# Seven gated-input panels of each pass computed as seven products of four matmuls

## The edit

Panels 15, 17, 19, 21, 23, 25 and 27 of each pass are made of seven products. The 1,024 inputs are split into two halves of four k, the outputs into w1 and w2, the tokens into their two halves, so that a panel is a 2 x 2 by 2 x 2 block product; each of the seven products is four matmuls. `x_sums` makes four sums of `xn` once in a pass (into B0, free behind the out-projection), `w_sums` four sums of each such panel's weights (into B1). The products rotate through PSUM banks 0 to 3. ScalarE copies the first product to `row(0)`, VectorE adds the others up in f32 rows, and Silu and the gating product read these rows.

```diff
+SP = (15, 17, 19, 21, 23, 25, 27)
+SP_ORDER = ("P1", "P2", "P6", "P5", "P7", "P4", "P3")
...
+        def product_panel(p, m):
+            n = len(SP) * p + SP.index(m)
+            li = ring_of_panel(m)
+            tensor.wait_ge(d_w[li % 8], ring_count(p, li))
+            tensor.wait_ge(v_hh, 64 * p + 2 * (m - 2) + 2)
+            tensor.wait_ge(v_xs, p + 1)
+            pan = wslot(li % 8)
+            for q, which in enumerate(SP_ORDER):
+                if which == "P6":
+                    tensor.wait_ge(v_ws, n + 1)
+                elif which == "P7":
+                    tensor.wait_ge(a_snap, n + 1)
+                elif which == "P4":
+                    tensor.wait_ge(v_sc11, n + 1)
+                elif which == "P3":
+                    tensor.wait_ge(v_su2, n + 1)
+                left = {"P1": pan[:, 0:512], "P2": pan[:, 512:1024], "P6": wsum(2), "P5": wsum(1), "P7": wsum(3),
+                        "P4": pan[:, 1536:2048], "P3": wsum(4)}[which]
+                for k in range(4):
+                    right = {"P1": xn(k, 0), "P2": xn(4 + k, 0), "P3": xn(4 + k, 1)}.get(which)
+                    if right is None:
+                        i = {"P6": 2, "P5": 1, "P7": 3, "P4": 4}[which]
+                        right = xsum(i)[:, k * 512:(k + 1) * 512]
+                    ins = tensor.matmul(bk[q % 4][:, :], left[:, k * 128:(k + 1) * 128], right, start=(k == 0), stop=(k == 3))
...
             for m in range(NA, 31):
-                panel(p, m)
+                if m in SP:
+                    product_panel(p, m)
+                else:
+                    panel(p, m)
...
+        def product_panel_silu(p, m):
+            n = len(SP) * p + SP.index(m)
+            scalar.wait_ge(t_q, 5 * n + 1)
+            scalar.activation(row(0), bk[0][:, :], AF.Copy, bias=0.0, scale=1.0).then_inc(a_snap, 1)
+            for t in range(2):
+                g = 64 * p + 2 * m + t
+                scalar.wait_ge((v_sc11, v_sc12)[t], n + 1)
+                scalar.wait_ge(v_hh, g - 1)
+                scalar.activation(stg[:, t * 512:t * 512 + 512], row(1 + t), AF.Silu, bias=0.0,
                                   scale=params[:, P_W1S + m:P_W1S + m + 1]).then_inc(a_sil, 1)
...
+        def x_sums(p):
+            b11, b12, b21, b22 = xhalf(0, 0), xhalf(0, 1), xhalf(4, 0), xhalf(4, 1)
+            vector.tensor_tensor(xsum3(1), b12, b11, ALU.subtract)
+            vector.tensor_tensor(xsum3(3), b22, b12, ALU.subtract)
+            vector.drain()
+            vector.tensor_tensor(xsum3(2), b22, xsum3(1), ALU.subtract)
+            vector.drain()
+            vector.tensor_tensor(xsum3(4), b21, xsum3(2), ALU.subtract).then_inc(v_xs, 1)
+
+        def w_sums(p, m):
+            li = ring_of_panel(m)
+            pan = wslot(li % 8)
+            a11, a12, a21, a22 = [pan[:, i * 512:(i + 1) * 512] for i in range(4)]
+            vector.wait_ge(d_w[li % 8], ring_count(p, li))
+            vector.wait_ge(t_w2, 64 * p + 2 * (m - 2) + 2)
+            vector.tensor_tensor(wsum(1), a21, a22, ALU.add)
+            vector.tensor_tensor(wsum(3), a11, a21, ALU.subtract)
+            vector.drain()
+            vector.tensor_tensor(wsum(2), wsum(1), a11, ALU.subtract)
+            vector.drain()
+            vector.tensor_tensor(wsum(4), a12, wsum(2), ALU.subtract).then_inc(v_ws, 1)
+
+        def product_panel_out(p, m):
...
+            vector.tensor_tensor(row(1), bk[1][:, :], row(0), ALU.add).then_inc(v_sc11, 1)
+            vector.wait_ge(t_q, 5 * n + 3)
+            vector.drain()
+            vector.tensor_tensor(row(0), bk[2][:, :], row(0), ALU.add).then_inc(v_su2, 1)
+            vector.wait_ge(t_q, 5 * n + 4)
+            vector.drain()
+            vector.tensor_tensor(row(2), bk[3][:, :], row(0), ALU.add)
+            vector.wait_ge(t_q, 5 * n + 5)
+            vector.drain()
+            vector.tensor_tensor(row(3), bk[0][:, :], row(2), ALU.add)
+            vector.tensor_tensor(row(0), bk[0][:, :], row(0), ALU.add)
+            vector.wait_ge(t_w1, 64 * p + 2 * m + 2)
+            vector.drain()
+            vector.tensor_tensor(row(0), bk[1][:, :], row(0), ALU.add)
+            vector.wait_ge(t_w2, 64 * p + 2 * m + 2)
+            vector.drain()
+            vector.tensor_tensor(row(2), bk[2][:, :], row(2), ALU.add).then_inc(v_sc12, 1)
+            vector.drain()
+            for t in range(2):
+                vector.wait_ge(a_sil, 64 * p + 2 * m + t + 1)
+                vector.scalar_tensor_tensor(hh(m, t), row(3 * t), params[:, P_W2S + m:P_W2S + m + 1],
+                                            stg[:, t * 512:t * 512 + 512], ALU.mult, ALU.mult).then_inc(v_hh, 1)
...
             for m in range(NA, 32):
+                if m == NA:
+                    x_sums(p)
                 if m == 31:
                     s2(p, 0)
-                panel_out(p, m)
+                if m in SP:
+                    product_panel_out(p, m)
+                else:
+                    panel_out(p, m)
+                if m + 2 in SP:
+                    w_sums(p, m + 2)
                 if m in (19, 23, 27, 30, 31):
...
```

More of the change, by code:

```diff
@@ L252, in xnt, with xhalf, xsum, xsum3 @@
         return el(T1 + 4096 + (idx % 4) * 1024, 1024)
+    def xhalf(c0, t):
+        return el(B2 + c0 * T, 4 * T).rearrange("p (k t n) -> p k t n", k=4, t=2)[:, :, t, :]
+    def xsum(i):
+        return el(B0 + (i - 1) * 2048, 2048)
+    def xsum3(i):
+        return xsum(i).rearrange("p (k n) -> p k n", k=4)
+    def wsum(i):
+        return el(B1 + (i - 1) * 512, 512)
     def sem(name):
@@ L276, in build_program @@
     v_var, a_r, v_cent, a_hn = sem("v_var"), sem("a_r"), sem("v_cent"), sem("a_hn")
+    v_xs, v_ws, t_q, a_snap = sem("v_xs"), sem("v_ws"), sem("t_q"), sem("a_snap")
+    v_sc11, v_su2, v_sc12 = sem("v_sc11"), sem("v_su2"), sem("v_sc12")
     t_w1, t_w2, a_sil, v_hh = sem("t_w1"), sem("t_w2"), sem("a_sil"), sem("v_hh")
@@ L669, in panel @@
                 ins.then_inc(t_w1 if w == 0 else t_w2, 1)
+        def product_panel(p, m):
[22 more added lines that the diff above has]
+                    ins = tensor.matmul(bk[q % 4][:, :], left[:, k * 128:(k + 1) * 128], right, start=(k == 0), stop=(k == 3))
+                if which == "P4":
+                    ins.then_inc(t_w1, 2)
+                elif which == "P3":
+                    ins.then_inc(t_w2, 2)
+                else:
+                    ins.then_inc(t_q, 1)
         def fc(p, f):
@@ L998, in panel_silu @@
                                   scale=params[:, P_W1S + m:P_W1S + m + 1]).then_inc(a_sil, 1)
+        def product_panel_silu(p, m):
[7 more added lines that the diff above has]
+                scalar.activation(stg[:, t * 512:t * 512 + 512], row(1 + t), AF.Silu, bias=0.0,
+                                  scale=params[:, P_W1S + m:P_W1S + m + 1]).then_inc(a_sil, 1)
         def snapshot(p, j):
@@ L1077, in _ @@
             for m in range(NA, 31):
-                panel_silu(p, m)
+                if m in SP:
+                    product_panel_silu(p, m)
+                else:
+                    panel_silu(p, m)
             snapshot(p, 0)
@@ new lines, in product_panel_out @@
+        def product_panel_out(p, m):
+            n = len(SP) * p + SP.index(m)
+            if m == SP[0]:
+                vector.wait_ge(d_scr[0], 16 * 6 * (p + 1))
+            vector.wait_ge(t_q, 5 * n + 2)
+            vector.wait_ge(a_snap, n + 1)
+            vector.drain()
[16 more added lines that the diff above has]
+            vector.tensor_tensor(row(2), bk[2][:, :], row(2), ALU.add).then_inc(v_sc12, 1)
+            vector.drain()
+            for t in range(2):
+                vector.wait_ge(a_sil, 64 * p + 2 * m + t + 1)
+                vector.scalar_tensor_tensor(hh(m, t), row(3 * t), params[:, P_W2S + m:P_W2S + m + 1],
+                                            stg[:, t * 512:t * 512 + 512], ALU.mult, ALU.mult).then_inc(v_hh, 1)
```

## The program it belongs to

```python
def _layernorm(x, eps=1e-5):
    m = x.mean(-1, keepdims=True); v = x.var(-1, keepdims=True)
    return (x - m) / sqrt(v + eps)

# x: 2 x 8192 x 1024; w1, w2: 4096 x 1024; h1, h2: 4096 x 4096; w3: 1024 x 4096
xn = _layernorm(x)
h  = silu((xn @ w1.T) * w1_s) * ((xn @ w2.T) * w2_s)   # the gated input; the change is here
h  = gelu((h @ h1.T) * h1_s)
h  = gelu((h @ h2.T) * h2_s)
x  = x + attn(xn) + (h @ w3.T) * w3_s   # attn: in-projection, convolution, gate, layernorm,
                                        # two dense layers with a residual, out-projection
```

## Where the time went without the edit

| | before |
|---|---|
| time, median of 3 | 2903.65 us |
| the profiled execution's own time | 2902.71 us |
| its span (slowest core) | 2901.2 us |
| spans of the 8 cores | 2898.6 to 2901.2 us |
| granted TensorE clock | 0.999 to 1.000 on all cores |
| PE busy | 2870.1 us (99%), 13,528 matmuls |
| VectorE busy | 1236.0 us (43%) |
| ScalarE busy | 556.5 us (19%) |
| GpSimd busy | 266.7 us (9%) |
| DMA | 305.08 MB, mean 105 GB/s |
| chain that ended last | PE 97%; of it line 732 (quads) 53%, line 668 (panels) 15% |

### One profiled run, no edit

How to read it: one execution, slowest core, us unless ns; L and a number is a source line. 1 busy time by engine, 2 the same in 40 slices (tenths; PEclk the granted TensorE clock), 3 DMA queues, 4 the chain that set the end, 5 groups by cost and what they waited for, 6 DMA issues and landing times.

```text
span 2901.2 us, 36746 instructions; the slowest of 8 cores (2898.6 to 2901.2 us)
## 1 busy us (share of the span) xinstructions
PE 2870.1 (99%) x13528; PEld 1304.3 (45%) x13528; DVE 1236.0 (43%) x1526; ACT 556.5 (19%) x918; POOL 266.7 (9%) x470
## 2 busy tenths in 40 slices
PE   7999999999999999999999999999999999999999
PEld 3444444444444444444444444444444444444444
DVE  4576332443333633333336772234333336333312
ACT  3444201111111111111124451011111111111100
POOL 1011100011110000001000011000000000000010
PEclk9999999999999999999999999999999999999999
DMA  8564964457776655557645557443555555555552
GB/s 159 80 95 77 141 139 82 68 93 115 114 114 105 118 93 93 93 93 216 137 103 88 88 87 124 127 73 66 92 94 93 93 108 98 95 93 93 93 189 84
DMA packets 108126, 305.08 MB, mean 105 GB/s; under 512 B 11440, under 2 KB 19248, under 8 KB 107696
## 3 DMA queue, kind: packets, MB, share of 16 engines
q0 software_dynamic: 75552, 243.36, 50.3%
q1 hardware_dynamic: 32400, 59.37, 6.7%
HBM read 504.60 MB, written 33.03 MB: 185 GB/s over the span
## 4 chain that ended last, share of the span: by engine, by line
PE 97%; DMA 1%; DVE 0%; DVEq 0%; SPq 0%; issue 0%; POOL 0%; ACT 0%; ACTq 0%; POOLq 0%
PE bk L732 53%; PE bk L668 15%; PE bk L570 8%; PE bk L821 7%; PE bk L719 4%; PE bk L703 4%; PE bk L686 4%; PE bk L614 3%; DMA ab<-x 1%; DMA ab<-w3b 1%; PE bk L549 0%; SPq L455 0%; DVE ab L1221 0%; PE bk L640 0%; PE bk L585 0%
## 5 line engine op out<-in xcount | busy, mean ns | idle before, releaser
L732 PE MATMUL bk<-ab 128*128 128x512 bf16 x7168 | 1548.2, 380 | 2.2 <-DVE af L1277 2.2
L732 PEld LDWEIGHTS bk<-ab 128*128 128x128 bf16 x7168 | 700.3, 98 | 849.4 <-issue 4.2
L668 PE MATMUL bk<-ab 128*128 128x512 bf16 x2048 | 443.7, 379 | 0.0
L1007 ACT ACTIVATE ab<-af,params_s 128x512 bf16<-128x512 f32 x196 | 141.4, 721 | 1062.5 <-DVE af L1277 601.9
L668 PEld LDWEIGHTS bk<-ab 128*128 128x128 bf16 x2048 | 200.0, 98 | 241.7
L570 PE MATMUL bk<-ab 128*128 128x512 bf16 x1024 | 227.1, 383 | 2.3 <-ACT ab L917 1.3
L821 PE MATMUL bk<-ab 128*128 128x512 bf16 x1024 | 223.1, 380 | 1.8 <-ACT ab L917 1.2
L1200 DVE SCALAR_TENSOR_TENSOR ab<-bk,params_s,stg 128x512 bf16<-128x512 f32 x128 | 94.2, 749 | 209.5 <-PE bk L668 183.6
L997 ACT ACTIVATE stg<-bk,params_s 128x512 bf16<-128x512 f32 x128 | 85.4, 683 | 436.0 <-PE bk L668 434.5
L570 PEld LDWEIGHTS bk<-ab 128*128 128x128 bf16 x1024 | 100.5, 98 | 124.3 <-issue 5.9
L821 PEld LDWEIGHTS bk<-ab 128*128 128x128 bf16 x1024 | 99.7, 98 | 122.2 <-issue 3.6
(11 more groups left out here) (89 smaller groups left out, 1650.0 us busy)
## 6 DMA issues: line engine op xcount, KB each, us to landing
ab<-h1T POOLq DMA_DIRECT2D x128, 512.0 KB, 6.4
ab<-h2T POOLq DMA_DIRECT2D x128, 512.0 KB, 6.3
ab<-w12T POOLq DMA_DIRECT2D x64, 512.0 KB, 6.4
ab<-inprojT POOLq DMA_DIRECT2D x32, 512.0 KB, 11.3
ab<-w3b POOLq DMA_DIRECT2D x32, 512.0 KB, 11.1
ab<-x SPq DMA_DIRECT2D x17, 512.0 KB, 8.9
af<-x SPq DMA_DIRECT2D x32, 256.0 KB, 3.8
ab<-convP POOLq DMA_DIRECT2D x16, 512.0 KB, 10.6
```

The source lines that it names most:

```text
L668: ins = tensor.matmul(bk[bank][:, :], pan[:, w, k, :], xn(k, t), start=(k == 0), stop=(k == HC - 1))
L732: ins = tensor.matmul(bk[bank][:, :], wpan(s, 16)[:, k, :], src(k), start=(k == 0), stop=(k == 15))
L1007: scalar.activation(dst, src, AF.Gelu, bias=0.0, scale=params[:, base + mm:base + mm + 1]).then_inc(inc, 1)
```

## A guess before measuring

The prediction took TensorE's matmul stream to bound the kernel where the change acts, with the added VectorE work hidden: 2903.65 - 12.1 (56 matmuls of 0.216 us) = 2891.6 us, range 2889 to 2897.

## Timing with the edit

New time over old: 0.997, so close to no change.

| | before | after |
|---|---|---|
| time, median of undisturbed runs | 2903.65 us | 2894.98 us |
| ratio, 95% interval | | 0.997 [0.9956, 0.9985] |
| the profiled execution's own time | 2902.71 us | 2895.52 us |
| its span (slowest core) | 2901.2 us | 2893.9 us |
| matmuls on PE | 13,528 | 13,472 |

PE is TensorE's matmul engine. The kernel is 8.7 us faster, 0.3%: a real gain, and within 2%. The last line is worked out from starts in PE's timeline (start us, duration us, engine, line, count); here are those of pass 0, before and after, and by both passes the stretch that was changed gives back 4.21 + 3.86 = 8.07 us.

A forecast was written before the change was run, and what follows sets the result against it.

The forecast's parts named there:

- A matmul costs 0.216 us and a product panel 6.04 us: TensorE's stream: 28 matmuls in place of 32 in 14 panels remove 56 x 0.216 = 12.1 us; such a panel lasts 6.04.
- VectorE has room for the added work: VectorE, a product panel with the ordinary one beside it: 9.5 us of work in a pair that TensorE needs 12.9 for.
- The four sums of the inputs: VectorE, once in a pass: they run 5 us beside panel 13, two panels ahead of their first use.
- Behind panels 19, 23 and 27 VectorE runs 1.5 us over the pair: Four sums of 1.23 us there bring VectorE's work to 14.4 us, 1.5 more than the pair.
- the slack of 3.5 us: The product two panels on needs its first bank back only some 3.5 us after its first product.
- the bank waits look covered: Three products, 2.6 us, lie between a product's end and its bank's next use; a copy or addition takes 0.7.
- the following pair catches up: VectorE after the four sums behind 19, 23 and 27: the following pair has slack to make up the 1.5 us.
- Slower if PE had to sit out additions, gating and weight sums in each product panel: Slower case: TensorE waits 3.87 us in each of 14 product panels, giving 2946 us; no chance of its own given.

## Looking back

### Why the prediction was nearly right, and where its sum failed

The prediction was 2891.6 us, 12.1 less than before, in a range of 2889 to 2897; measured were 2895 us, 8.7 less. The main cause of the gain is the one it named: 14 panels of 28 matmuls in place of 32, 56 matmuls of 0.216 us that were on the path of an engine that is busy for 99% of the span. The main cause of the shortfall is a wait of PE (TensorE's matmul engine) for VectorE in four of the fourteen panels, 4.0 us by the lengths of those panels; the 0.6 us by which 12.1 - 4.0 differs from 8.7 is less than the 1.0 us over which the runs behind one median spread. No term of the forecast's sum stood for that wait: its range held the result by its width.

- **A matmul costs 0.216 us and a product panel 6.04 us.** Right: the ten product panels that wait for nothing take 6.04 us. With panels 21 and 25 made ordinary again, the ten that are left shortened the changed stretch by 8.63 us, 0.863 each.
- **VectorE has room for the added work.** Right for the sum: a pair of a product and an ordinary panel keeps it busy for 9.27 us of 12.95 (forecast 9.5), and its busy time rose by 96 us while the kernel grew faster. The four sums of the inputs, 4.95 us beside panel 13, held nothing up.
- **Behind panels 19, 23 and 27 VectorE runs 1.5 us over the pair, and the slack of 3.5 us covers that; the bank waits look covered.** This step failed behind 19 and 23, in both figures. The four sums for layer h1 that stand there hold VectorE for 4.91 us. Of the pair's idle time only the 0.71, 0.98 and 1.03 us ahead of the next panel's first addition can be used up by then, which leaves 2.19; measured, that addition comes 2.28 us late (4.39 us after the panel's start and not 2.11), not 1.5. And 3.5 us after the panel's start (16 x 0.216) is when the fifth product wants the first bank back, which ScalarE's copy frees. The addition frees the second bank, for the sixth product, at 20 x 0.216 = 4.32 us; it needs the second product as well, starts 2.11 us into an undisturbed panel and takes 0.69. That leaves 1.52 us of slack, not 3.5. The difference, 2.28 - 1.52 = 0.76 us, is the wait that the trace shows in three of the four (with the 0.15 us from the addition's end, 5.08 us after the panel's start, to the next matmul at 5.23, the panel loses 0.91); the fourth is 1.11 us on every core, where VectorE began the sums 0.44 us late (on the core shown) with no releaser in the trace, a cause that stays open. That the following pair catches up was right: panel 23's first addition again starts 2.12 us after its panel, and behind 27, where no product panel follows, nothing waits.
- **Slower if PE had to sit out additions, gating and weight sums in each product panel.** This did not happen; the other ten wait for nothing.

Four runs with one thing changed in each show the cause; in times each is set against the kernel before, run beside it. With the four sums split in two halves, one behind panels 19 and 23 and one behind 21 and 25, and no work left out, all four waits were gone and the kernel took 12.2 us less than before. With 21 and 25 made ordinary again PE waited at no product panel, the kernel took 9.4 us less, and the changed stretch 8.63 us less, against 8.07 with all fourteen: those four had gained nothing. With 21 and 25 alone as product panels there was no wait either, and 3.2 us were saved: it takes both, the sums and a product panel ahead of them. With 1.68 us more of VectorE work for each product panel, those four waits, three of 0.76 us and one of 1.11, grew to 2.42 and no others appeared; that kernel took 2.7 us more than the one before, and 3.4 us of its time on the core shown went to matmuls at a lower granted clock behind two of those waits.

The Trainium skill, "TensorE: Matmul & The Clock Gate", section "Architectural detail: the array is 16× 32×32, not 1× 128×128", states that VectorE's queue is strictly first in, first out. The trace agrees: the addition of panel 21 had its copy from ScalarE and its second product by about 1.7 us after the panel's start, and started 4.39 us after it, behind the sums and the gating of panel 20 that stood ahead of it.

### What to carry to other kernels

An engine that is less than half busy can still stop the bounding one: hold each addition that frees a bank against the moment when the bank is wanted, with the longest block of work that can stand ahead of it in the queue, and count the slack from that addition's last operand. A block that is not urgent is worth cutting into pieces that fit the idle time of one step; here that alone brought the missing third of the gain.

### What the runs showed of the hardware that was not expected

A wait of 2.42 us of PE was followed by half clock in some cases and not in others, on the same core and in the same place of the two passes. With the weight sums written three times over, so that VectorE's queue was 1.68 us longer for each product panel, 17 of the 32 waits on the 8 cores were followed by slower matmuls. On the core shown these were the two of pass 0: the mean granted clock over the next eight matmuls was 0.55 and 0.67 of full speed, down to 0.50 (the level of 1.2 GHz) in one stretch of 1.67 us, and each cost 1.7 us; the two of pass 1 went on at 1.00 (2.4 GHz). Cores 4 and 7 did the same, cores 0 to 3 slowed behind one wait of each pass, and core 6 behind three. In the kernel with the plain change, behind waits of 0.76 and 1.11 us, the matmuls went on at 0.216 us each. Why one wait of 2.42 us was followed by half clock and another was not stays open.
